# Routed instead of dense experts in an adaLN block with a depth router, eight experts and an FP4 feed-forward

## What was changed

Each chosen token goes through its two experts only. The eight chosen tiles form two routed groups of four. For a routed group, VectorE and a small `count` matmul work out for each token and each of its two experts a row in a list sorted by expert, in which every expert begins on a tile border; the list has 15 tiles. GpSimd scatters the normed rows to DRAM by indirect DMA (`scat`), they are read back by tiles (`xs`), transposed (`xT`), and each tile goes through one expert, whose weights are loaded for that tile by a number read at run time, into a ring of eight places of 526 KB. The results are stored (`ys`) and fetched back to the tokens' places by indirect DMA (`back`); ScalarE scales them by the gates (`weigh`), and TensorE adds them, the bias and `acc` with identity matmuls (`moe`). The norms' centring and scaling go from VectorE to ScalarE (`hn`, `n1c`, `n2c`), the last scaling and sum from VectorE and GpSimd to ScalarE (`yn`, `yo`) and TensorE (`yx`). For three units the gate is ScalarE's Silu, in place of Tanh and one more VectorE operation. A sixth auxiliary PSUM bank takes the place of the banks of the experts' results. The lists of steps of all engines are new: all three groups' routing stands ahead of the first expert, and the feed-forward of the chosen tiles behind the last one or beside the second routed group.

```diff
+ROUTED = ((0, 4), (4, 4))
+NR = len(ROUTED)
+RT = 4
+SLOTS = RT * 2 + E - 1
+RING = 8
+WROW = HID + HC * D + HC
...
+spare.10.2 hT.1.0 spare.4.3 hr.1.0 spare.4.4 srow.1.0 place.0.0 wqT.0.1 hT.2.0 wqT.0.0 perm.0.0-1 scol.1.0 hT.2.1
...
+n2.1.0 logits.1.0 spare.6.10 n1.2.0 spare.3.11 mix.2.0 inproj.2.0 inproj.2.3 inproj.2.2 count.0.0 gateT.1.0
+inproj.2.1 soft.2.0 attn.2.0 h2T.1.0 n2.2.0 gu.1.0 logits.2.0 gu.1.1 xT.0.0 h2T.0.0 up.0.0 gu.0.0 up.0.1 xT.0.1
+up.0.2 down.0.0 up.0.3 down.0.1 xT.0.2 down.0.2 up.0.4 down.0.3 up.0.5 count.1.0 xT.0.3 down.0.4-5 up.0.6-7 gu.0.1
+down.0.6 gateT.2.0 down.0.7 up.0.8-9 down.0.8 up.0.10 down.0.9 up.0.11 down.0.10 up.0.12 down.0.11 up.0.13 down.0.12
...
+gu.2.3 xT.1.2-3 up.1.4 down.1.2 up.1.5 down.1.3 dn.1.0 up.1.6 down.1.4 moe.4.0 up.1.7 moe.3.0 down.1.5 up.1.8
+down.1.6 up.1.9 down.1.7 up.1.10 down.1.8 up.1.11 down.1.9 up.1.12 down.1.10-11 up.1.13-14 down.1.12-13 hqT.0.0
+down.1.14 h2T.3.0 dn.0.0 gu.3.0 hqT.2.0 gu.3.1 h2T.4.0 yx.1.0 gu.4.0 yx.0.0 gu.4.1 dn.2.0 hqT.2.1 moe.5.0 dn.2.1
...
+pl.2.1 lgB.0.0 n2A.1.0 n1A.2.0 n2B.1.0 fin.1.0 n1B.2.0 lgA.1.0 smB.2.0 lgB.1.0 which.0.0 ix.2.1 mix.2.0 yA.2.0
+slot.0.0 yA.2.1 expert.0.0 yB.2.0 fq.1.0 ix.2.0 attn.2.0 smD.2.0 gsel.0.0 fqb.1.0 n2A.2.0 fq.0.0 n2B.2.0 fqb.0.0
...
+SP_ORDER = """
+w.0.0-6 xs.0.0 w.0.7 xs.0.2-3 xs.0.1 w.0.8-12 ys.0.0 w.0.13-14 ys.0.1 w.1.0-3 xs.1.0 w.1.4 xs.1.1 w.1.5-6 ys.0.2
+w.1.7 ys.0.3 xs.1.2-3 w.1.8-11 ys.1.0 w.1.12-14 ys.1.2 ys.1.1 ys.1.3
...
+                if kind == "w":
+                    j = a * SLOTS + i
+                    sp.wait_ge(expert_ready, N_EXPERT[("expert", a, 0)])
+                    if j >= RING:
+                        wait_down(sp, *divmod(j - RING, SLOTS))
+                    e = sp.value_load(expert[0:1, a, i:i + 1], min_val=0, max_val=E - 1)
+                    sp.dma_start(w_ring[:, j % RING, :], moe_w[bass.DynSlice(e, 1), :, :].rearrange("o p c -> (o p) c")
+                                 ).then_inc(ld_w[j % RING], 16)
+                elif kind == "xs":
...
+                    sp.dma_start(xs[:, s0 % XS:s0 % XS + s1 - s0, :], rows_in[a][s0 * P:s1 * P, :].rearrange("(s p) d -> p s d", p=P)
+                                 ).then_inc(ld_xs[i], 16)
...
+                elif kind == "ys":
...
+                        wait_aux_taken(sp, "down", a, s, 0)
+                    sp.dma_start(rows_out[a][s0 * P:s1 * P, :].rearrange("(s p) d -> p s d", p=P), ys[:, s0:s1, :]
+                                 ).then_inc(ys_stored[a], 16)
...
+                elif kind == "scat":
...
+                    pool.wait_ge(n2x_ready, N_N2[("n2c", g, 0)])
+                    pool.wait_ge(zeroed[a], 16)
+                    nc.gpsimd.indirect_dma_start(
+                        out=rows_in[a][:, :], out_offset=bass.IndirectOffsetOnAxis(ap=slot_ix[:, a, i:i + 1], axis=0),
+                        in_=n2x[:, b, :], in_offset=None).then_inc(scattered[a], 16)
+                elif kind == "back":
...
+                    nc.gpsimd.indirect_dma_start(
+                        out=yg[:, k * RT + t, :], out_offset=None, in_=rows_out[a][:, :],
+                        in_offset=bass.IndirectOffsetOnAxis(ap=slot_ix[:, a, k * RT + t:k * RT + t + 1], axis=0)
+                    ).then_inc(y_back[ROUTED[a][0] + t], 16)
...
+                elif kind == "hn":
+                    n, c0 = LN[("h", a)], GROUPS[a][0] * HALVES
+                    act.wait_ge(shift_ready, N_SHIFT[("lnB", a, 0)])
+                    for t in range(4 * i, 4 * i + 4):
+                        last = A.activation(hx[:, c0 + t, 0:D], hx[:, c0 + t, 0:D], ACT.Identity, scale=rstd[:, n, t:t + 1],
+                                            bias=shift[:, n, t:t + 1])
+                    last.then_inc(hn_ready, 1)
...
                 elif kind == "gelu":
...
                     act.wait_ge(up_full, j + 1)
-                    for h in range(k):
-                        hc = (i * k + h) % HC
-                        last = A.activation(h1T[:, m % 2, hc, 0:n], up_ps[j % UP_BANKS][:, h * n:(h + 1) * n], ACT.Gelu,
-                                            bias=col("moe_b1", e * HC + hc))
+                    for hc in range(HC):
+                        last = A.activation(h1T[:, j % 2, hc, :], up_ps[j % UP_BANKS][:, hc * P:(hc + 1) * P], ACT.Gelu,
...
+                elif kind == "ev":
+                    s0, s1 = 2 * i, min(2 * i + 2, SLOTS)
...
+                    A.activation(ys[:, s0:s1, :], aux("down", a, s0, 0)[:, 0:(s1 - s0) * D].rearrange(
+                        "p (s d) -> p s d", d=D), ACT.Copy).then_inc(aux_taken("down", a, s0, 0), 1)
+                elif kind == "weigh":
...
+                    for t in range(first, first + tiles):
+                        act.wait_ge(y_back[t], 32)
+                        for k in range(2):
+                            c = k * RT + t - ROUTED[r][0]
+                            last = A.activation(yg[:, c, :], yg[:, c, :], ACT.Copy, scale=gate_2[:, r, c:c + 1])
+                    last.then_inc(weighed, 1)
...
+                elif kind == "yn":
...
+                    for j in range(t):
+                        b = UNITS[a][2] + 2 * i + j
+                        last = A.activation(yn[:, q % 2, j, :], aux("dn", a, i, 0)[:, j * P:(j + 1) * P], ACT.Copy,
+                                            scale=gbT[:, b:b + 1])
+                    last.then_inc(aux_taken("dn", a, i, 0), 1)
...
+                elif kind == "lnC":
...
-                    for t in range(ch):
-                        last = V.scalar_tensor_tensor(hx[:, c0 + t, 0:D], hx[:, c0 + t, 0:D], mv[:, n, t, 0:1],
-                                                      mod_r[:, b0 + t // HALVES, CA, :], ALU.subtract, ALU.mult)
...
+                    dve.wait_ge(hn_ready, N_HN[("hn", a, i)])
...
+                    part = hx[:, c0 + 4 * i:c0 + 4 * i + 4, 0:D].rearrange("p (b h) d -> p b h d", h=HALVES)
+                    V.tensor_tensor(part, part, mod_r[:, b0 + 2 * i:b0 + 2 * i + 2, CA - 1, :].unsqueeze(2).broadcast_to(
+                        [P, 2, HALVES, D]), ALU.mult).then_inc(h_ready, 1)
...
-                elif kind == "bias2":
...
-                    V.tensor_tensor(acc[:, bs, :], acc[:, bs, :], aux(kind, a, 0, 0)[:, 0:nb * D].rearrange(
-                        "p (t d) -> p t d", d=D), ALU.add).then_inc(aux_taken(kind, a, 0, 0), 1)
...
-                elif kind == "acc":
...
-                    for t in range(tiles):
-                        b = first + t
-                        last = V.scalar_tensor_tensor(acc[:, b, :], down_ps[:, t, :], gate[:, b, i:i + 1], acc[:, b, :],
-                                                      ALU.mult, ALU.add)
-                    last.then_inc(down_done, 1)
-                    dve.wait_ge(down_done, m + 1)
+                    dve.wait_ge(gate_ready, N_GATE[("lgB", a, 0)])
...
+                elif kind == "slot":
+                    src = aux("count", a, 0, 0)
+                    total = src[:, RT * E:(RT + 1) * E]
+                    wait_aux_full(dve, "count", a, 0, 0)
+                    link(V.scalar_tensor_tensor(n_over[:], ramp[:, 0:RT].unsqueeze(1).broadcast_to([P, E, RT]), float(P),
+                                                total.unsqueeze(2).broadcast_to([P, E, RT]), ALU.mult, ALU.is_lt))
...
+                elif kind == "expert":
...
+                    link(V.tensor_tensor(past[:], ramp[:, 0:SLOTS].unsqueeze(2).broadcast_to([P, SLOTS, E]),
+                                         after_t[:].unsqueeze(1).broadcast_to([P, SLOTS, E]), ALU.is_ge))
+                    link(V.reduce_sum(n_past[:], past[:], AX_X))
+                    V.tensor_scalar(expert[:, a, :], n_past[:], float(E - 1), None, ALU.min).then_inc(expert_ready, 1)
...
-                elif kind == "yo":
...
-                    V.tensor_tensor(yo[:, q % 2, 0:t, :], aux("dn", a, i, 0)[:, 0:t * D].rearrange(
-                        "p (t d) -> p t d", d=D), mod_r[:, b:b + t, GB, :], ALU.mult).then_inc(aux_taken("dn", a, i, 0), 1)
...
+                elif kind == "moe":
...
                     pe.wait_ge(ld_b2, MAXB * 16)
-                    full(mm(o[:, 0:nb * D], gateT[0:nb * E, :], b2_s[0:nb * E, 0:nb * D]), *key)
+                    wait_aux_taken(pe, "attn", g, 0, 0)
+                    mm(o[:, 0:n], gateT[0:nb * E, g, :], b2_s[0:nb * E, (first - b0) * D:(first - b0) * D + n], True, False)
+                    mm(o[:, 0:n], ident[:], acc[:, first:first + tiles, :].rearrange("p t d -> p (t d)"), False, False)
+                    pe.wait_ge(weighed, N_WEIGHED[("weigh", a, 0)])
+                    for k in range(2):
+                        last = mm(o[:, 0:n], ident[:], yg[:, k * RT + t0:k * RT + t0 + tiles, :].rearrange(
+                            "p t d -> p (t d)"), False, k == 1)
...
+                elif kind == "count":
...
+                            pe.wait_ge(sel_ready, N_SEL[("lgB", g, 0)])
```

(160 more changed lines are left out.)

509 lines of the change are left out of this document (296 added, 213 removed).

## The computation

```python
h = _layernorm(x) * (1 + ca) + sa
# inside _L0_attn_ref, on h: k = 128 of the 256 tokens of each sequence
scores = (relu(h @ modr_w1 + modr_b1) @ modr_w2 + modr_b2)[..., 0]
topk_scores, topk_idx = top_k(scores, k);  w = softmax(topk_scores)
tok = take(h, sort(topk_idx))
tok = tok + gated_projection(_ln(tok, ln1_w, ln1_b))
n2 = _ln(tok, ln2_w, ln2_b)
rw, sel_e = top_k(softmax(n2 @ moe_r_w + moe_r_b), 2);  rw = rw / rw.sum(-1)
gate = zeros(N, 8).at[arange(N), sel_e].add(rw)
h1 = gelu(einsum('nd,edh->enh', n2, moe_w1) + moe_b1, exact)
eo = einsum('enh,ehd->end', h1, moe_w2) + moe_b2
tok = tok + einsum('end,ne->nd', eo, gate)
attn = h.at[sorted_idx].set(tok * w)
# outside
x = x + ga * attn
h = _layernorm(x) * (1 + cb) + sb
x = x + gb * fp4_linear(silu(fp4_linear(h, w_gate)) * fp4_linear(h, w_up), w_down)
```

## The kernel as it stood

| | |
|---|---|
| time, median of 3 (lowest to highest) | 244.77 us (244.59 to 247.06) |
| span of the profiled execution | 243.2 us |
| TensorE matmul (PE) busy | 216.8 us, 89%, 1416 instructions |
| TensorE weight load (PEld) busy | 176.8 us, 73% |
| VectorE (DVE) busy | 198.6 us, 82%, 657 instructions |
| ScalarE (ACT) busy | 128.7 us, 53%, 340 instructions |
| GpSimd (POOL) busy | 80.7 us, 33%, 103 instructions |
| moved by DMA | 12.01 MB |
| chain that ended last | DVE 47%, PE 35%, issue 9% of the span |

### Its profile

The page is one execution under the profiler, slowest core; times in us unless marked ns, Lnnn a source line. Parts: engine busy times, 40 slices in busy tenths (PEclk is TensorE's granted clock), DMA queues, the critical chain, the costliest instruction groups (busy, mean ns, idle before and its releaser), DMA issues.

```text
span 243.2 us, 4483 instructions
## 1 busy us (share of the span) xinstructions
PE 216.8 (89%) x1416; PEld 176.8 (73%) x1421; DVE 198.6 (82%) x657; ACT 128.7 (53%) x340; POOL 80.7 (33%) x103
## 2 busy tenths in 40 slices
PE   2998998998979999988999999989999998996970
PEld 1354667798968769867887788978878987984740
DVE  4789998999998999993875979969978996789950
ACT  2253656976925954653754545643555656542320
POOL 7591127501562100470021121012422250653861
PEclk9999999999988999999999999999999999999796
DMA  6699682200010000010000000000000000000100
GB/s 157 175 323 368 220 312 68 58 0 0 13 34 3 0 0 0 12 35 1 3 0 0 0 3 1 0 3 0 3 22 1 0 26 0 13 32 1 35 32 22
DMA packets 9126, 12.01 MB, mean 49 GB/s; under 512 B 1184, under 2 KB 5256, under 8 KB 9104
## 3 DMA queue, kind: packets, MB, share of 16 engines
q1 hardware_dynamic: 8080, 9.63, 12.0%
q0 software_dynamic: 1024, 2.10, 3.0%
HBM read 10.65 MB, written 1.07 MB: 48 GB/s over the span
## 4 chain that ended last, share of the span: by engine, by line
DVE 47%; PE 35%; issue 9%; DMA 2%; ACT 2%; POOL 2%; SPq 0%; DVEq 0%; ACTq 0%
PE aux_ps L1085 12%; PE up_ps L1085 11%; PE down_ps L1085 10%; DVE acc L1002 6%; DVE qa L797 4%; DVE q_am L784 3%; DVE stats L754 3%; PE aux_ps L1088 3%; DVE qa L798 2%; DVE hh L1058 2%; DVE hh L1054 2%; DVE ffa L1034 2%; DVE q_ri L786 2%; DVE qa L788 2%; DVE q_sc L785 1%
## 5 line engine op out<-in xcount | busy, mean ns | idle before, releaser
L693 ACT ACTIVATE h1T<-up_ps,par 128x256 f32<-128x256 f32 (+1 forms) x160 | 57.3, 429 | 39.4 <-PE up_ps L1085 37.7
L1085 PE MATMUL down_ps<-w_s,h1T 128*128 128x128 f32 x512 | 65.8, 279 | 5.0 <-DVE acc L1002 5.0
L1085 PEld LDWEIGHTS down_ps<-w_s,h1T 128*128 128x128 f32 x512 | 62.1, 193 | 9.9 <-issue 8.9
L1085 PE MATMUL up_ps<-n2T,w_s 128*128 128x256 f32 (+1 forms) x320 | 66.0, 344 | 0.9 <-ACT h1T L693 0.9
L1085 PEld LDWEIGHTS up_ps<-n2T,w_s 128*128 128x128 f32 x320 | 50.5, 193 | 6.9 <-issue 2.2
L1002 DVE SCALAR_TENSOR_TENSOR acc<-down_ps,gate,acc 128x128 f32<-128x128 f32 x64 | 20.1, 346 | 14.3 <-PE down_ps L1085 13.9
L504 POOL TENSOR_TENSOR rstd<-veps,half_pow 128x2 f32<-128x2 f32 (+3 forms) x17 | 15.2, 896 | 44.1 <-DVE veps L759 43.9
L410 POOL TENSOR_TENSOR hq<-qa,q_sc 128x704 f32<-128x704 f32 x7 | 9.7, 1391 | 42.9 <-DVE qa L798 42.9
L578 ACT ACTIVATE qb<-qa 128x704 f32<-128x704 f32 (+5 forms) x20 | 11.5, 573 | 22.9 <-DVE qa L788 22.9
L1085 PE MATMUL aux_ps<-w_guT,h2T 128*128 128x352 f32 x64 | 22.8, 480 | 0.0
L521 POOL DMA_INDIRECT xp<-x_dram,row_ix x16 | 16.3, 1022 | 16.5 <-DVE row_ix L904 13.2
(11 more groups left out here) (189 smaller groups left out, 340.1 us busy)
## 6 DMA issues: line engine op xcount, KB each, us to landing
w_s<-moe_w_dram SPq DMA_DIRECT2D x16, 256.0 KB, 5.5
mod_r<-mod_dram SPq DMA_DIRECT2D x1, 2048.0 KB, 7.6
mod_r<-mod_dram SPq DMA_DIRECT2D x1, 768.0 KB, 4.4
hx<-x_dram SPq DMA_DIRECT2D x2, 256.0 KB, 4.0
hx<-x_dram SPq DMA_DIRECT2D x1, 512.0 KB, 6.3
wmod_s<-wmod_dram SPq DMA_DIRECT2D x1, 256.0 KB, 4.6
w_in_s<-w_in_dram SPq DMA_DIRECT2D x1, 256.0 KB, 5.5
w_gu_s<-w_gu_dram SPq DMA_DIRECT2D x2, 128.0 KB, 5.6
```

Of the source, the lines that this page charges most:

```text
L693: last = A.activation(h1T[:, m % 2, hc, 0:n], up_ps[j % UP_BANKS][:, h * n:(h + 1) * n], ACT.Gelu, bias=col("moe_b1", e * HC + hc))
L1085: return nc.tensor.matmul(o, lhsT=l, rhs=r, start=start, stop=stop)
```

## Forecast, written ahead of the run

The prediction saw TensorE and VectorE both nearly full before, and three stages that overlap little after: 102 us to the first expert matmul + 76 for the tiles + 54 behind them = 232 us, between 218 and 247.

## Measured

Slower: a run takes 7.2% more time than it did.

The changed kernel takes 265.96 us (median of 4, 261.48 to 267.92) against 244.81 us before. Two of the four runs were disturbed and are left out, here and in the experiments alike: the other two, 261.48 and 264.11 us, give 262.8 us, and a ratio of 1.0723 with a 95% interval of 1.0641 to 1.0805.

A forecast was written before the change was run, and what follows sets the result against it.

The forecast's parts named there:

- a saving that is mostly given back as lost overlap: TensorE and VectorE: expert matmuls 131.8 to about 62 us, VectorE 198.6 to about 168; TensorE's gain mostly lost again.
- the front: Start to first routed group's rows known: about 75 us of VectorE work, 93% busy after 20 us, near 87 us.
- the hand-over: Rows known to first expert matmul: eight 1.02 us transfers, landing, read back, transpose, beside seven weight loads; ends near 102 us.
- the expert stage: First to last expert tile: 30 tiles and mixed-in work keep TensorE about 76 us, to 178; weight loads just keep up.
- the end: Behind the last tile: store, fetches about 14 us, some 30 us of VectorE work, last 9 to 11 us; 54 in all.
- The way to a slower end: Chained stages stall on DRAM round trips, first expert near 112 us, weight loads stretch tiles by 10 us: 252 us.

## Review

### Why the prediction was wrong

The prediction was 232 us with a top of 247; the time is 262.8 us. It forecast a saving that is mostly given back as lost overlap, which is what happened, but it mis-sized the loss by so much that the time moved the other way. Its sum goes by four stretches, and in the profiled run, with a span of 262.1 us, each came out longer: the front by 7.0 us, the hand-over by 8.8, the expert stage by 3.9 and the end by 10.4, 30.1 us in all.

**The main cause of the slower kernel** is the order of the stages. In the new lists all routing stands ahead of the first expert. Made alone in the old kernel (with half of the experts' hidden units left out, which brings the experts' matmuls to the routed amount, without lists or transfers), this order took the time from 239.0 to 264.3 us, by 25.3 us. The routing is a chain of short steps that hop between engines. From 40 to 100 us the old order kept VectorE 93% busy, with expert and feed-forward steps in the gaps of that chain; with the routing alone it was 73%. In the routed kernel, VectorE was busy 67 of the first 94 us, 71%. That the order costs the routed kernel itself as much was not shown: that kernel keeps a little feed-forward beside its routing.

**The saving it was to be set against was small.** With the experts' work halved in the old kernel and all else kept, the time fell by 5.4 us only; with 11.4 us of work taken from VectorE it fell by 9.0 us. The prediction saw both engines nearly full, but never put a price on the saving by itself. In the Trainium skill, "Perfetto Trace Analysis", section Identifying the Most-Contended Engine, matmul busy time is called a poor measure of how close TensorE is to its roofline, and the busy share of the weight loads is named as one to use instead. This case fits: matmuls were busy 89% of the span, weight loads 73% and VectorE 82%, and taking half of the experts away was worth 2%.

**The front, up to the first routed group's places in the list (its slots), was put at 87 us and took 94.** The step that failed took 75 us of VectorE's work to be done at 93%, the busy share from 20 to 40 us of the old kernel. No expert ran in that window either (the first expert matmul came at 40.0 us), and the share did not last: behind 20 us VectorE was 76% busy here. The work was mis-sized too, the other way: up to the slots VectorE did 67 us and not 75. With 67 us the prediction's own sum would have given about 77 us, so the miss of 7 us is small by luck. TensorE's granted clock is a part of it: 1.00 to 29 us, it was 0.55 from 29 to 63 us, mostly the lower of the two levels (1.2 GHz), behind a stretch with more gaps than before (7.15 of 10 us busy from 20 to 30, against 8.84). With 49 filler matmuls in those gaps the clock stayed at 1.00, the slots came at 87.1 us and the time fell by 6.2 us; VectorE was then busy 67 of 87 us, 77%, still far from 93%. The Trainium skill, "TensorE: Matmul & The Clock Gate", section What's actually happening, says that the default is the throttled state and that activity lifts it. The trace agrees in that the fillers held the clock; a TensorE that the profile calls busy did not lift it, since from 30 to 35 us it was busy all 5.00 us at 0.50.

**The hand-over, from the slots to the first expert matmul, was put at 15 us and took 23.8,** from 94.0 to 117.8 us. The prediction counted transfers: scatters, landing, read back, weight loads. They are there, but they did not end the wait alone: without scatters and fetches the slots came at 94.9 us and the first expert still began at 119.1 us, since the third group's norm and logits and an unchosen tile's feed-forward stand ahead of it in TensorE's list. The step that failed is reading the wait from the data it needs and not from the list that the engine works off in order.

**The expert stage was put at 76 us and took 79.9** (117.8 to 197.7): right in size. That TensorE sets it was only half right: without the transfers the stage took 72.2 us, with TensorE busy 71.8 of them, but with half of the expert matmuls left out of the routed kernel it still took 75.3 us, and the time fell by 2.5 us, which is within the scatter. There the trips through DRAM stand in the way: the GELU of the last eleven tiles stands behind the weighing of the first group's results in ScalarE's list.

**The end, behind the last expert matmul, was put at 54 us and took 64.4.** All three of its terms were too short. Store and fetches were put at 14 us, and the last fetched rows were weighed 18.6 us behind that matmul; then some 30 us of VectorE work were to follow and 32.8 went by, in which VectorE was busy 26.0 us; and the last stretch, put at about 10 us, took 13.0, from VectorE's last instruction to the end. Without the transfers the whole end took 58.7 us. Together the transfers cost 12.6 us (250.2 us without them), in the expert stage and behind it; leaving them out won nothing in the first hand-over.

**The way to a slower end that the prediction named,** round trips through DRAM that hold the first expert back to 112 us and weight loads that stretch the tiles by 10 us, 252 us in all, was right that the first expert comes late (117.8 us) but not on the reason, since without the scatters it came at 119.1 us. The weights came at the rate that was needed, 256 GB/s with all else in the first 42 us of the stage, and the view of waits has none on one of their loads.

Removing the transfers and warming the front are worth 12.6 and 6.2 us apart, which together would bring 262.8 to about 244 us, if they added up; that was not run. Nor was a routed kernel with experts beside the routing, nor the norms on ScalarE by themselves. The 25.3 us of the order hold for the order that was run, each part in its old sequence and not tuned anew, on two chips whose times for the kernel before differ by 0.8 us, and they include the fall of the clock.

### What to carry to other kernels

Before an engine's work is cut, leave half of it out of the old kernel and time that: it prices the saving without the cost of the new way. If work that is cut or moved was what filled the gaps of a chain of short steps, price that chain alone, at the density that it has alone, and with the clock that TensorE is granted there. The Trainium skill, "Perfetto Trace Analysis", section Optimization Strategy, says that stages with different limits may gain from being interleaved; here taking an interleaving apart cost 25.3 us. Where data-dependent routing needs a count over all tokens, smaller groups whose experts start earlier might keep other work beside it; this was not tried.

### What the runs showed of the hardware

TensorE's clock gave part of a saving back: with the experts halved in the old kernel the mean granted clock fell from 0.977 to 0.904, and the matmul time by 39 us, where half of the experts' 131.8 us is 66.

A short VectorE operation can last until a GpSimd operation beside it ends. The scale of 44 blocks took 0.18 or 0.19 us four times of seven in the changed kernel, and 1.29, 1.92 and 1.94 us the other three, each time ending 0.05 to 0.07 us behind a GpSimd operation. Two lines of VectorE's timeline:

```profile
161.16 0.18 DVE L989 TENSOR_SCALAR q_sc<-q_am 128x44 f32<-128x44 f32 x1
...
170.61 1.92 DVE L989 TENSOR_SCALAR q_sc<-q_am 128x44 f32<-128x44 f32 x1
```

and the line of GpSimd's timeline that the second runs into, which ends at 172.48 us, 0.05 us before it:

```profile
171.09 1.39 POOL L495 TENSOR_TENSOR hq<-qa,q_sc 128x704 f32<-128x704 f32 x1
```

In "Perfetto Trace Analysis", section Optimizing Scalar/DVE Operations, the Trainium skill says that the two engines share a port to SBUF; the lines fit that, and no run here tells it from another reason.
